# Another order of score, turned-maxima and value products, and other filler counts, in four one-batch attentions

## The diff under test

- A group's value products, before one quarter at step 3 of its own group, two at step 0 and one at step 1 of the next, become two at step 3 and two at step 1 of the next (A1, A2, A3). In AS they stay as they were.
- In every step the last of the new score tiles is issued after the transposed scores.
- At step 3 `maxima_T` of the next group comes ahead of the value products.
- Fillers: in A1 and A3 (3, 3, 3, 2) becomes (2, 1, 2, 1) for the steps of the first group, and (0, 1, 1, 0) becomes (0, 1, 0, 0) for those of the others. Among the score tiles ahead of the first group, 3 behind every second tile become 2, in all four attentions.
- `VALUE_FILL` is 0 everywhere, `READ_AT`, `MT_AT` and `LEAD` keep the values that were written into the code before.

```diff
--- before.py
+++ after.py
@@ -64,10 +64,15 @@
 TURN = [0, 1, 2, 0, 1, 2, 0, 1]
 BACK = [2, 2, 5, 3, 3, 3, 3, 3]
 GAP_FILL = (6, 3, 2)
-LEAD = 13
+LEAD = {'A1': 13, 'A2': 13, 'A3': 13, 'AS': 13}
 STRIPS_AT = (0, 6, 8, 10)
+LEAD_FILL = {'A1': 2, 'A2': 2, 'AS': 2, 'A3': 2}
+MT_AT = {'A1': 3, 'A2': 3, 'A3': 3, 'AS': 1}
+VALUES_AT = {'A1': (((), ()), ((2, 3), ()), ((), ()), ((), (0, 1))), 'A2': (((), ()), ((2, 3), ()), ((), ()), ((), (0, 1))), 'A3': (((), ()), ((2, 3), ()), ((), ()), ((), (0, 1))), 'AS': (((0,), ()), ((1,), ()))}
+READ_AT = {'A1': 2, 'A2': 2, 'A3': 2}
+VALUE_FILL = {'A1': 0, 'A2': 0, 'AS': 0, 'A3': 0}
 STEPS = {"A1": 4, "A2": 4, "AS": 2, "A3": 4}
-FILL = {"A1": ((3, 3, 3, 2), (0, 1, 1, 0)), "A2": ((1, 1, 1, 1), (0, 0, 0, 0)), "AS": ((3, 3), (1, 1)), "A3": ((3, 3, 3, 2), (0, 1, 1, 0))}
+FILL = {'A1': ((2, 1, 2, 1), (0, 1, 0, 0)), 'A3': ((2, 1, 2, 1), (0, 1, 0, 0)), 'A2': ((1, 1, 1, 1), (0, 0, 0, 0)), 'AS': ((3, 3), (1, 1))}
 CT_AT = 3
 STRIP_ORDER = (("sq", 0), ("sk", 0), ("sk", 1), ("sk", 2), ("sq", 1), ("sk", 3), ("sq", 2), ("sq", 3))
 
@@ -400,12 +405,12 @@
         def score_order(ph):
 
             per = 8 // STEPS[ph]
-            users = [("S", n) for n in range(LEAD)] + [("MT", 0)]
+            users = [("S", n) for n in range(LEAD[ph])] + [("MT", 0)]
             for g in range(NG):
                 for k in range(STEPS[ph]):
-                    ahead = LEAD + 8 * g + per * k
+                    ahead = LEAD[ph] + 8 * g + per * k
                     users += [("S", n) for n in range(ahead, min(ahead + per, 8 * NG))]
-                    if k == STEPS[ph] - 1 and g + 1 < NG:
+                    if k == MT_AT[ph] and g + 1 < NG:
                         users.append(("MT", g + 1))
             return {user: i % 3 for i, user in enumerate(users)}
 
@@ -1018,15 +1023,14 @@
                 if ph == "AS":
                     value_rows(ph, bt, ps_av)
                 maxima_T(ph, bt, 0)
-                last_step = STEPS[ph] - 1
                 for g in range(NG):
                     for k in range(STEPS[ph]):
                         if ph == "AS" and k == 0 and g >= 2:
                             read_values(ph, bt, g - 2)
-                        if ph != "AS" and k == 2 and g:
+                        if ph != "AS" and k == READ_AT[ph] and g:
                             read_values(ph, bt, g - 1)
                         pair_exponentials(ph, bt, g, k)
-                        if k == last_step and g + 1 < NG:
+                        if k == MT_AT[ph] and g + 1 < NG:
                             maxima_T(ph, bt, g + 1)
                         if ph == "AS" and g == NG - 1 and k == 0:
                             read_values(ph, bt, NG - 2)
@@ -1193,6 +1197,10 @@
                             wait(pe, "sq_done", cnt.at("sq_done", ph, bt, NG - 1))
                 last_exp = unit(ph, g, HG * (kt // 2) + HG - 1) if ph == "A0" else step_at(ph, g, 2 * (kt // 2) + 1)
                 wait(pe, "exp_done", cnt.at("exp_done", ph, bt, last_exp))
+                if ph != "A0":
+                    for _ in range(VALUE_FILL[ph]):
+                        pe.matmul(ps_av[:, S:2 * S].rearrange("p (n d) -> p n d", n=2), ident_b[:, :],
+                                  ident_b[:, :].rearrange("p (o d) -> p o d", o=1).to_broadcast([128, 2, 128]), start=True, stop=True)
                 buf = g % 2
                 for j in range(HG):
                     mm = pe.matmul(ps_av[32 * j:32 * j + 32, q0:S], vaug[p][:, kt, HG * g + j, :],
@@ -1428,7 +1436,7 @@
                 if ph == "AS":
                     for name, g in STRIP_ORDER:
                         strips(ph, bt, g, name)
-                for n in range(LEAD):
+                for n in range(LEAD[ph]):
                     if ph == "AS" and n == 10:
                         wait(pe, "sq_done", cnt.at("sq_done", ph, bt, NG - 1))
                         value_product(ph, bt, ps_av)
@@ -1438,27 +1446,28 @@
                             keep_clock(4, ps_m)
                     scores(ph, bt, n // 8, n % 8)
                     if n % 2:
-                        keep_clock(3, ps_t[0] if ph == "AS" else ps_m)
+                        keep_clock(LEAD_FILL[ph], ps_t[0] if ph == "AS" else ps_m)
                 maxima_T(ph, bt, 0)
                 steps, nkt = STEPS[ph], ATT[ph]["nk"] // 128
                 for g in range(NG):
                     for k in range(steps):
                         open_pair(ph, bt, g, k)
-                        ahead = LEAD + 8 * g + 8 // steps * k
-                        for n in range(ahead, min(ahead + 8 // steps, 8 * NG)):
+                        ahead = LEAD[ph] + 8 * g + 8 // steps * k
+                        first = 8 // steps - 1
+                        for n in range(ahead, min(ahead + first, 8 * NG)):
                             scores(ph, bt, n // 8, n % 8)
                         own_transposed(ph, bt, g, k)
-                        if ph == "AS":
-                            late = () if not g else ((0, 1), ())[k] if g == NG - 1 else ((0,), (1,))[k]
-                        else:
-                            late = ((1, 2), (3,), (), ())[k] if g else ()
-                        for kt in late:
+                        if ahead + first < 8 * NG:
+                            scores(ph, bt, (ahead + first) // 8, (ahead + first) % 8)
+                        late, early = VALUES_AT[ph][k]
+                        if ph == "AS" and g == NG - 1:
+                            late = ((0, 1), ())[k]
+                        for kt in late if g else ():
                             values(ph, bt, g - 1, kt)
-                        if k == 3:
-                            for kt in (0, 1) if g == NG - 1 else (0,):
-                                values(ph, bt, g, kt)
-                        if k == steps - 1 and g + 1 < NG:
+                        if k == MT_AT[ph] and g + 1 < NG:
                             maxima_T(ph, bt, g + 1)
+                        for kt in (0, 1) if early and g == NG - 1 else early:
+                            values(ph, bt, g, kt)
                 wait(pe, "av_read", cnt.at("av_read", ph, bt, NG - 2))
                 for q in range(QT):
                     take_score_bank(q, "on_done", cnt.at("on_done", ph, bt, q))
```

## The computation

```python
x = x + L0_xattn(layernorm(x), ctx, ...); x = x + L0_ffn(...)       # A0, F0
x = x + L1_xattn(layernorm(x), ctx, ...); x = x + L1_moe(...)       # A1, F1
x = x + L2_xattn(layernorm(x), ctx, ctx, ..., mask); x = x + L2_ffn(...)  # A2; AS (causal self attention) and F2
x = x + L3_xattn(ctx, ctx, layernorm(x), mask, ...); x = x + L3_moe(...)  # A3, F3
# every attention:
scores = einsum('bhqd,bhkd->bhqk', q, k) / sqrt(depth)   # A2, AS, A3 masked
attn = softmax(scores, axis=-1)
ctx = einsum('bhqk,bhkd->bhqd', attn, v)
```

## Baseline

| what | us |
|---|---|
| median of 3 runs (lowest, highest) | 589.92 (589.5, 590.85) |
| the profiled execution, its own time | 589.04 |
| its span on the slowest core (core 4) | 587.2 |
| spans of all cores | 575.2 to 587.2 |
| A1 on core 4, from its turned tokens to its last output product | about 297.5 to 344 |
| A2, AS, A3 in the same way | 384.5 to 428; 435 to 471; 502 to 548 |

### Its profile

One profiled execution on the slowest core, in us unless ns is written; L12 is line 12 of the kernel. 1 busy time (PEld: TensorE's weight loads), 2 busy tenths in 40 slices (PEclk: granted clock), 3 DMA queues, 4 the chain that ended last, 5 costly groups with the idle time before them and its releaser, 6 DMA issues.

```text
span 587.2 us, 11238 instructions; the slowest of 8 cores (575.2 to 587.2 us)
## 1 busy us (share of the span) xinstructions
PE 528.4 (90%) x4200; PEld 308.8 (53%) x4200; DVE 364.8 (62%) x926; ACT 319.3 (54%) x608; POOL 159.7 (27%) x342
## 2 busy tenths in 40 slices
PE   5649899999999999997789989999989989899995
PEld 2324555555555655553334349934444469353594
DVE  4637799897988888556868224267145256671343
ACT  2016678888888887845615545416632433165441
POOL 5233345334434422123021304011011313113040
PEclk9999899999999999999989599999999699996998
DMA  5817172736296380004240000070010000910000
GB/s 152 229 59 204 62 182 86 206 110 181 74 256 189 111 223 21 2 1 142 109 127 1 1 1 2 1 215 2 26 47 1 2 0 1 244 46 1 0 1 10
DMA packets 42401, 48.88 MB, mean 83 GB/s; under 512 B 6566, under 2 KB 26300, under 8 KB 42348
## 3 DMA queue, kind: packets, MB, share of 16 engines
q1 hardware_dynamic: 42348, 48.17, 28.7%
HBM read 35.11 MB, written 13.04 MB: 82 GB/s over the span
## 4 chain that ended last, share of the span: by engine, by line
PE 72%; DVE 10%; issue 7%; ACT 5%; DMA 2%; SPq 2%; POOL 2%; POOLq 0%; DVEq 0%; ACTq 0%
PE ps_av L1198 15%; PE ps_s L1128 13%; PE ps_t L1094 9%; PE ps_s L1521 5%; PE ps_t L1500 4%; DVE mx L1648 4%; PE ps_t L1180 3%; PE ps_t L1141 3%; PE ps_t L1224 2%; PE ps_t L1210 2%; PE ps_t L1229 2%; PE ps_t L1167 1%; PE ps_s L1500 1%; PE ps_t L1261 1%; ACT prob L862 1%
## 5 line engine op out<-in xcount | busy, mean ns | idle before, releaser
L1648 DVE TENSOR_REDUCE mx<-ps_s 128x1 f32<-128x512 f32 x320 | 203.5, 684 | 49.5 <-PE ps_s L1128 48.7
L862 ACT ACTIVATE prob<-ps_t 128x512 f32<-128x512 f32 x256 | 139.3, 598 | 29.0 <-PE ps_t L1141 27.0
L1128 PE MATMUL ps_s<-kst,qst 32*128 32x512 f32 (+2 forms) x384 | 125.3, 507 | 12.3 <-DVE mx L1648 9.8
L1198 PE MATMUL ps_av<-prob,vaug 128*32 128x256 f32 (+1 forms) x1472 | 107.5, 407 | 0.9 <-ACT avs L928 0.5
L1128 PEld LDWEIGHTS ps_s<-kst,qst 32*128 32x128 f32 x384 | 52.9, 191 | 80.1 <-issue 35.9
L1094 PE MATMUL ps_t<-ident_b 128*128 128x512 bf16 x262 | 76.9, 395 | 4.4 <-DVE own_veps L1604 4.4
L879 ACT ACTIVATE prob<-ps_t 128x1024 f32<-128x1024 f32 (+1 forms) x56 | 55.1, 994 | 42.6 <-PE ps_t L1180 42.6
L1141 PE MATMUL ps_t<-qmx,kst 32*128 32x256 f32 x512 | 71.0, 339 | 0.8 <-ACT prob L862 0.7
L710 POOL CAST mpart<-mx 128x8 bf16<-128x8 f32 x48 | 10.8, 226 | 197.4 <-DVE mx L1648 147.5
L1198 PEld LDWEIGHTS ps_av<-prob,vaug 128*32 128x32 f32 x1472 | 38.7, 113 | 31.6 <-issue 5.3
L1141 PEld LDWEIGHTS ps_t<-qmx,kst 32*128 32x128 f32 x512 | 43.4, 189 | 3.7 <-ACT prob L862 1.5
(11 more groups left out here) (288 smaller groups left out, 763.8 us busy)
## 6 DMA issues: line engine op xcount, KB each, us to landing
kst<-k_parts SPq DMA_DIRECT2D x32, 256.0 KB, 4.4
k_parts<-k_hi SPq DMA_DIRECT2D x22, 256.0 KB, 3.3
w_ffn<-in_F_w SPq DMA_DIRECT2D x18, 256.0 KB, 4.2
qst<-q_parts SPq DMA_DIRECT2D x32, 128.0 KB, 4.9
kst<-k_parts SPq DMA_DIRECT2D x3, 1024.0 KB, 5.5
k_parts<-k_lo SPq DMA_DIRECT2D x11, 256.0 KB, 4.0
ctxT<-in_ctxT SPq DMA_DIRECT2D x8, 256.0 KB, 3.4
q_parts<-q_hi SPq DMA_DIRECT2D x16, 128.0 KB, 2.4
```

The source lines that it names most:

```text
L862: nc.scalar.activation(dst[:, S * kt:S * kt + w], ps_t[TURN[unit(ph, g, n) % 8]][:, 0:w], ACT.Exp).then_inc(sig["exp_done"], 1)
L1128: pe.matmul(ps_s[bank][:, 0:nk], q_strips[strip, g, q * 128:(q + 1) * 128], kst[bt.parity][strip, g, 0:nk], start=True, stop=True).then_in ...
L1198: mm = pe.matmul(ps_av[32 * j:32 * j + 32, q0:S], vaug[p][:, kt, HG * g + j, :], prob[:, buf, j, S * kt:S * (kt + 1) - q0], start=(kt == 0 ...
L1648: dve.tensor_reduce(mx[:, buf, i:i + 1], src, AX.X, ALU.max, negate=True).then_inc(sig["max_done"], 1)
```

## Timing with the edit

The edit saved 3.5% of the run time.

The changed kernel took 570.02 us (4 runs, 569.7 to 570.19) where the kernel before, on the same chip, took 590.38 us: a ratio of 0.965, with a 95% interval of 0.9627 to 0.9675, or 20.4 us less. The forecast was 586.0 us, 581.0 to 592.0. The profiled execution took 569.7 us, its span was 567.8 us on core 0, and the cores lie between 565.6 and 567.8; before they lay between 575.2 and 587.2.

The account below looks back on a forecast made before the run. The prediction took TensorE to set the pace, with VectorE as a floor about 1 us below. Gains of 5.1 us, less about 1 us returned as waits, left 4 us: 586.0 us, between 581.0 and 592.0.

Parts of the forecast that it names:

- The clock: Fewer fillers may drop A1's and A3's clock earlier; three more groups at 2.3 us each give about 593 us; slower: 0.27.
- That TensorE sets the pace: Where the change acts, TensorE has almost no idle time: busy all 7.40 us of A1's group 0, 6.61 of 7.00 of group 1.
- The five fillers of group 0: In A1 and A3, removing 5 of 11 fillers, 0.39 us each, was counted as 1.0 us gained in group 0.
- The new places of the values: Two quarters of values fill the wait for the turned maxima's copy: 0.1 us a group, 0.4 an attention.
- VectorE as a floor about 1 us below: VectorE, busy 6.11 us of group 0, lies about 1 us below TensorE and leaves at most 1.3 us of gain there.
- Nothing in the lead: Score tiles ahead of the first group: fillers run beside the maxima, so removing some was counted as no gain.
- 0.1 us for AS: AS, whose values stay in place, was expected to gain only 0.1 us.
- The sum at full clock: Four attentions: A1 and A3 2.3 us each, A2 0.4, AS 0.1; sum 5.1, about 1 expected back, leaving 4 us.
- 1 us given back: About 1 us of the 5.1 us sum was expected back as waits for maxima and exponentials.

## Looking back

### Why the prediction was wrong

The forecast was 586.0 us, the result 570.0. The main cause of the outcome is the new order of the work, not the smaller number of fillers: with the order alone and the old filler counts the kernel took 575.6 us (15.3 less than before on the same chip), with the new filler counts alone 588.4 (no measurable difference). And the larger half of the gain is the clock: on the slowest core before, A1, AS and A3 together took 13.2 us more than on a core whose granted clock stayed at its upper level, and after the change no core has a stretch at the lower level in the four attentions; 9.3 us are less time at full clock.

- **The clock** is the step that failed most. The forecast named it only as a danger, that fewer fillers would let it fall earlier, and took the stretches at the lower level on the slowest core as given: it put their end at nothing, without a reason, where they were worth up to 13.2 us. The danger is real: with the new filler counts in the old order the clock of every core fell in at least one attention, and the 3.7 us that the fillers saved at full clock were lost again. But the order works the other way, and more. With the score tiles put back ahead of the transposed scores the clock of all eight cores fell in AS, and the kernel took 580.0 us; with the values and the turned maxima put back it fell on all eight in A1 or A3, and the kernel took 582.8. The two parts are needed together: the score order alone, in the kernel before, gave 587.0 us for 591.1. The Trainium skill, "TensorE: Matmul & The Clock Gate", section "A second HAM failure mode: psum-queue depth-cycling", describes a kernel whose TensorE pauses briefly between groups of matmuls, often enough that its clock goes back and forth between half and full. The traces agree in part: in the kernel before, the stretches in AS began about 7 us after its group 0 did, behind waits of 0.61 and 0.39 us for maxima; but four cores with the same waits kept their clock in AS.
- **That TensorE sets the pace** was right. At full clock A1's group 0 went from 6.54 to 5.14 us between the copies of the turned maxima, and TensorE was busy all 6.54 us before and 5.04 after.
- **The five fillers of group 0**, counted as 1.0 us, were well sized beside the new order, where they were worth 0.94 us (6.08 to 5.14); in the old order they were worth 0.46 (6.54 to 6.08).
- **The new places of the values**, counted as 0.1 us a group and 0.4 an attention, are the term of the sum at full clock that was sized worst: with the fillers new, values and turned maxima in their new places took A1 from 40.0 to 38.4 us, 1.6 us, with the score tiles still in their old order. The new score order, which the sum left out, took it on to 37.8.
- **VectorE as a floor about 1 us below** was wrong. The forecast allowed at most 1.3 us in group 0, from a window of 7.40 us in which VectorE was busy 6.11; but that window holds the first 0.8 us of group 1 too. In group 0 itself VectorE was busy 5.67 of 6.54 us, which would leave 0.9. The gain was 1.40, with VectorE busy 4.87 of 5.14 us. The score tiles run about a group and a half ahead, so a single group can be faster than its own eight maxima of 0.68 us; they fall into the groups behind, where VectorE was busy 3.5 instead of 3.0 us in group 2. With the new filler counts in the old order it was busy 5.65 of 6.08 us: there the floor was near.
- **Nothing in the lead** was mis-sized: fewer fillers among the score tiles ahead of the first group gave 0.4 us in each cross attention and 0.8 in AS (11.79 to 11.03 us).
- **0.1 us for AS**, as its values stay, overlooked the score order, which changes there too: four score tiles a step, the last of which waited 0.61 us for a maximum with the transposed scores behind it. Group 0 of AS went from 5.34 to 4.74 us; AS gained 1.4, lead and group 0 together.
- **The sum at full clock**, 5.1 us less 1 us given back, measured 9.3: A1 and A3 3.5 each instead of 2.3, A2 0.85 instead of 0.4 (the other half is its lead), AS 1.4. Nothing was given back: TensorE stood still 2.05 us in A1 after and 1.99 before. Order and fillers together gave more than the sum of each alone (4.2 and 3.7 us).

What decides whether a core falls, that is, whether a stretch at the lower level begins in an attention, is settled only in part. More work around the same waits keeps the clock up: with two more fillers in each of AS's first four steps TensorE still stood still 1.0 us in group 0, no core fell in AS, and the kernel took 586.2 us, less than the 591.1 before. And the instant matters: with AS of the changed kernel only begun later, by 9 fillers, two of eight cores fell in it and the time was 577.0 us, where the fillers themselves account for about 1.5; with the score order alone six of eight fell in AS, and none when AS was begun later by 11 fillers. So a part of the 20.4 us is owed to where the shorter stages put the attentions behind them, and a change elsewhere could take it back. How large that part is, was not measured. But the order counts at the same instant too: with the score tiles put back, three cores began AS within 0.15 us of where six cores of the changed kernel began it, as counted on the regular beat on which each core's clock changes; the three fell and the six didn't. Nor is it shown what in the places of the values and turned maxima keeps the clock up in A1 and A3: at full clock TensorE stands still there about as long after as before. The two were put back together only; which of them counts wasn't tried.

### What to carry to other kernels

Before an attention is priced, compare its duration and granted clock on all cores: where the slowest core differs from the fastest by stretches at the lower clock, those stretches are a term of the sum, to be won as well as lost. In an engine that works in written order, put what waits for nothing ahead of what waits for another engine: in AS's group 0 that gave 0.6 us at full clock. Judge a filler by the clock of all cores as well as by its own time: in the new order the removal of fillers saved 5.6 us, in the old nothing that could be measured.

### What was not expected of the hardware

The same instructions with the same waits lost the clock on six of eight cores in one kernel, on none in another, and on none again when only their start was moved by 11 fillers. On each core the changes of the clock (710 in all profiles) lie on a regular beat, within 0.01 us, and the place of AS against that beat differed between these three kernels; but the place alone doesn't decide, as two cores of one kernel began AS at the same place within 0.01 us and only one fell. Once the clock had fallen, AS took 35.9 to 39.8 us (in the kernel with the score tiles put back); the same AS took 32.3 on cores that kept it (new filler counts in the old order). Such a stretch in AS costs as much as the whole change gained at full clock in any attention, 3.5 us, or more.
